# Mixing steps placed by their length in the head pairs of a fused decoder layer

### Which function is being tuned?

```python
x = layernorm(x + attention(x))      # silu(qkv), masked q k^T with decay, RMS norm, sigmoid gate, w_out
def step(carry, kv_t):               # the mixing: k = x, v = context, over the 128 tokens of a sequence
    p, q, o = carry
    no = maximum(o, u + kt); A = exp(o - no); E = exp(u + kt - no)
    y = (A * p + E * vt) / (A * q + E)
    no2 = maximum(w + o, kt); A2 = exp(w + o - no2); E2 = exp(kt - no2)
    return (A2 * p + E2 * vt, A2 * q + E2, no2), y
x = layernorm(x + mixing(x, context))
x = layernorm(x + moe(x))            # softmax gate, top 2 of 8, capacity 320, plus 0.2 * shared(x)
```

### What does the change do?

Each step of the mixing gets a place by name, so that several may share a place and a place may be empty. The exponentials become steps of their own, two steps of two operations are cut in two (`den_kept`/`den_new`, `num_kept`/`quot0`, and the product `new_kept` ahead of `num_new`). The first split of the shared tokens moves from behind the third head pair of the last group to the place behind the `places` step, in its last head pair; the split of the expert bias matrix moves to the place behind `quot3`. The steps of the last group's mixing (`LATE`) keep their units and their order.

```diff
-STEPS = ("ms sum1 stats1 x1 key0 key1 top diff keep_arg exp_args keep_arg_d exp_args_d new_terms num den den_kept "
-         "num_kept num_new quot1 quot2 quot3 mix0 mix1 x2 x2T0 x2T1 logits choice places").split()
-AT = {name: n for n, name in enumerate(STEPS)}
+PLACE = dict(ms=0, sum1=2, stats1=3, x1=4, key0=5, key1=6, top=7, diff=8, keep_arg=8, exp_args=9, keep_arg_d=10, exp_args_d=10,
+             exps=11, exps_d=12, new_terms=12, num=12, new_kept=13, den=14, den_kept=15, den_new=16, num_kept=16, quot0=17, quot1=18,
+             quot2=19, num_new=20, quot3=20, mix0=22, mix1=23, x2=24, x2T0=25, x2T1=26, logits=27, choice=28, places=29)
+STEPS = list(PLACE)
+def steps_at(place):
+    return [name for name in STEPS if PLACE[name] == place]
...
 # ScalarE
-                for n, (when, keep, new) in enumerate(((AT["keep_arg_d"], keep_e, new_e), (AT["new_terms"], keep_d, new_d))):
+                for n, (when, keep, new) in enumerate((("exps", keep_e, new_e), ("exps_d", keep_d, new_d))):
...
 # VectorE
+                if "den_new" in now:
                     link(v.tensor_tensor(keep_e[:], keep_e[:], new_d[:], ALU.add))
-                if at == AT["num_kept"]:
-                    v.tensor_tensor(mix[:], keep_d, num[:, 0:GL], ALU.mult)
-                if at == AT["num_new"]:
+                if "num_kept" in now:
+                    link(v.tensor_tensor(mix[:], keep_d, num[:, 0:GL], ALU.mult))
+                if "new_kept" in now:
+                    dve.wait_ge(s["exps_done"], 2 * m + 2)
                     link(v.tensor_tensor(diff[:], new_d[:], ctx_sb[:], ALU.mult))
+                if "num_new" in now:
                     v.tensor_tensor(mix[:], mix[:], diff[:], ALU.add)
-                for n, when in enumerate((AT["num_kept"], AT["quot1"], AT["quot2"], AT["quot3"])):
-                    if at == when:
+                for n, when in enumerate(("quot0", "quot1", "quot2", "quot3")):
+                    if when in now:
...
                 for hp in range(NP):
-                    pair(g, hp, lambda place: mixing(g - 1, PLACES * hp + place), ends=last and hp == NP - 1)
-                    if last and hp == 2:
-                        split_x2(0)
-                    if last and hp == 4:
-                        dve.wait_ge(s["sign_done"], 3)
-                        split_wu(0)
+                    def step(place):
+                        mixing(g - 1, steps_at(PLACES * hp + place))
+                        if last and PLACES * hp + place == PLACE["quot3"] + 1:
+                            dve.wait_ge(s["sign_done"], 3)
+                            split_wu(0)
+                        if last and PLACES * hp + place == PLACE["places"] + 1:
+                            split_x2(0)
+                    pair(g, hp, step, ends=last and hp == NP - 1)
```

More of the change, by code:

```diff
@@ L68 @@
 PLACES = 4
-STEPS = ("ms sum1 stats1 x1 key0 key1 top diff keep_arg exp_args keep_arg_d exp_args_d new_terms num den den_kept "
-         "num_kept num_new quot1 quot2 quot3 mix0 mix1 x2 x2T0 x2T1 logits choice places").split()
-AT = {name: n for n, name in enumerate(STEPS)}
-assert len(STEPS) <= PLACES * NP
-def steps(first, last):
-    return range(AT[first], AT[last] + 1)
+PLACE = dict(ms=0, sum1=2, stats1=3, x1=4, key0=5, key1=6, top=7, diff=8, keep_arg=8, exp_args=9, keep_arg_d=10, exp_args_d=10,
+             exps=11, exps_d=12, new_terms=12, num=12, new_kept=13, den=14, den_kept=15, den_new=16, num_kept=16, quot0=17, quot1=18,
+             quot2=19, num_new=20, quot3=20, mix0=22, mix1=23, x2=24, x2T0=25, x2T1=26, logits=27, choice=28, places=29)
+STEPS = list(PLACE)
+assert max(PLACE.values()) < PLACES * NP
+def steps_at(place):
+    return [name for name in STEPS if PLACE[name] == place]
 def wait_apart(eng, sem, value, waits):
@@ L332, in decoder_layer @@
         LATE = dict(ms=2, sum1=2, stats1=4, x1=4, key0=6, key1=6, top=6, diff=7, keep_arg=8, exp_args=9, keep_arg_d=10,
-                    exp_args_d=10, new_terms=11, num=12, den=13, den_kept=14, num_kept=15, num_new=16, quot1=17, quot2=18,
+                    exp_args_d=10, exps=10, exps_d=11, new_terms=11, num=12, den=13, den_kept=14, den_new=14, num_kept=15, quot0=15,
+                    new_kept=16, num_new=16, quot1=17, quot2=18,
                     quot3=19, mix0=21, mix1=21, x2=22, x2T0=24, x2T1=24, logits=25, choice=26, places=27)
@@ L339, in late_steps @@
         def late_steps(n):
-            return [AT[name] for name in STEPS if LATE[name] == n]
+            return [name for name in STEPS if LATE[name] == n]
         val_bank = val_ps[:].rearrange("p b c -> p (b c)")
@@ L669, in scatter, with mixing @@
                     bounds_check=E * SLOTS - 1, oob_is_err=False).then_inc(s["scattered"], 16)
-            def mixing(m, at, first_batch=False, late=False):
-                if at == AT["ms"]:
+            def mixing(m, now, place=None, first_batch=False):
+                if "ms" in now:
                     inverse_root(ROOTS * m + 1, rms[:], rms_var[:])
-                if at in (AT["stats1"], AT["mix1"]):
-                    inverse_root(ROOTS * m + (2 if at == AT["stats1"] else 3), rstd[:, 0:GB], var_eps[:, 0:GB])
-                if at == AT["quot3"]:
+                for n, when in enumerate(("stats1", "mix1")):
+                    if when in now:
+                        inverse_root(ROOTS * m + 2 + n, rstd[:, 0:GB], var_eps[:, 0:GB])
+                if "quot3" in now:
                     wait_apart(pool, s["quot_done"], m + 1, waits)
                     g_.tensor_tensor(out=mix[:], in0=mix[:], in1=keep_e[:], op=ALU.mult).then_inc(s["mix_done"], 1)
-                n = at - AT["top"]
-                if 0 <= n < K * GB and not first_batch:
-                    if n == 0:
+                if place is not None and 0 <= place - PLACE["top"] < K * GB and not first_batch:
+                    if place == PLACE["top"]:
                         wait_apart(pool, s["rows_done"], ONE + m, waits)
-                    scatter(*divmod(n, K))
+                    scatter(*divmod(place - PLACE["top"], K))
             def rest(n, lead, parts_, whole, done):
@@ L737, in step @@
                     def step(place):
-                        mixing(g - 1, PLACES * hp + place, first_batch)
+                        mixing(g - 1, steps_at(PLACES * hp + place), PLACES * hp + place, first_batch)
                         if hp == place == 0:
@@ L788, in rests_of_weights, with scatters_at @@
                         rest_w2(w, 3)
+            def scatters_at(n):
+                units = (6, 7, 8, 9, 10, 10, 11, 12)
+                return [divmod(i, K) for i in range(K * GB) if units[i] == n]
             for n in range(NB * UNITS):
@@ L802, in _ @@
                     send(BLOCKS[at - 1][1])
-                for step in late_steps(n):
-                    mixing(NG - 1, step, late=True)
+                mixing(NG - 1, late_steps(n))
+                for b, k in scatters_at(n):
+                    if (b, k) == (0, 0):
+                        wait_apart(pool, s["rows_done"], ONE + NG - 1, waits)
+                    scatter(b, k)
                 sent = n - LATE["places"] - 1
@@ L915, in turn, with mixing @@
                 m.then_inc(s[done], 1)
-            def mixing(m, at, late=False):
-                if at == AT["ms"]:
+            def mixing(m, now, late=False):
+                if "ms" in now:
                     pe.wait_ge(s["rows_done"], ONE + m)
@@ L926, in mixing @@
                     i.then_inc(s["ms_done"], 1)
-                for c, when in enumerate((AT["key0"], AT["key1"])):
-                    if at == when:
+                for c, when in enumerate(("key0", "key1")):
+                    if when in now:
                         if c == 0:
@@ L936, in mixing @@
                         turn([(turn_bank(c, late)[:, b * T:(b + 1) * T], x1[:, b, c * P:(c + 1) * P]) for b in range(GB)], "key_turned")
-                for c, when in enumerate((AT["mix0"], AT["mix1"])):
-                    if at == when:
+                for c, when in enumerate(("mix0", "mix1")):
+                    if when in now:
                         if c == 0:
@@ L945, in mixing @@
                              "mix_turned")
-                for c, when in enumerate((AT["x2T0"], AT["x2T1"])):
-                    if at == when:
+                for c, when in enumerate(("x2T0", "x2T1")):
+                    if when in now:
                         if c == 0:
@@ L953, in mixing @@
                         turn([(turn_bank(c, late)[:, b * T:(b + 1) * T], row[:, b, c * P:(c + 1) * P]) for b in range(GB)], "x2_turned")
-                if at == AT["logits"]:
+                if "logits" in now:
                     pe.wait_ge(s["x2_copied"], 2 * m + 2)
@@ L960, in mixing @@
                     i.then_inc(s["logit_done"], 1)
-                if at == AT["places"]:
+                if "places" in now:
                     pe.wait_ge(s["onehot_done"], m + 1)
@@ L1028, in _ @@
```

(59 more changed lines are left out.)

### Where does the old version spend its time?

How to read it: one execution, slowest core, us unless ns; L and a number is a source line. 1 busy time by engine, 2 the same in 40 slices (tenths; PEclk the granted TensorE clock), 3 DMA queues, 4 the chain that set the end, 5 groups by cost and what they waited for, 6 DMA issues and landing times.

```text
span 1050.3 us, 18582 instructions
## 1 busy us (share of the span) xinstructions
PE 963.0 (92%) x6524; PEld 892.4 (85%) x6528; DVE 676.2 (64%) x1175; ACT 474.5 (45%) x881; POOL 536.8 (51%) x445
## 2 busy tenths in 40 slices
PE   5799999999999999999989997989699999999960
PEld 4699998988998988998878987878699999999960
DVE  3755545679666688666898667954346655556564
ACT  4454543352333342333433343735356666566523
POOL 5675754444323473322764346966525544555453
PEclk9999999999999999999999999999889999999995
DMA  7657567675454553456544531520234333233054
GB/s 254 208 170 266 184 240 235 198 221 172 134 168 162 185 156 119 163 181 204 182 136 143 187 112 53 190 100 31 69 112 126 100 124 107 92 135 108 18 171 167
DMA packets 90510, 159.67 MB, mean 152 GB/s; under 512 B 9246, under 2 KB 41282, under 8 KB 90434
## 3 DMA queue, kind: packets, MB, share of 16 engines
q1 hardware_dynamic: 83842, 138.58, 40.1%
q0 software_dynamic: 6592, 20.08, 5.4%
HBM read 113.91 MB, written 45.76 MB: 152 GB/s over the span
## 4 chain that ended last, share of the span: by engine, by line
PE 73%; DVE 15%; issue 4%; DMA 3%; ACT 2%; POOL 1%; SPq 1%; DVEq 0%; ACTq 0%; POOLq 0%
PE proj_ps L853 19%; PE y_ps L1061 10%; PE val_ps L865 8%; PE y_ps L900 7%; PE proj_ps L1054 7%; PE mixed_ps L887 5%; PE score_ps L877 4%; PE score_ps L1054 3%; PE mixed_ps L1054 3%; PE val_ps L1061 2%; PE turn_ps L914 2%; DVE pre L1406 1%; DVE gated L1371 1%; DVE den L1442 1%; ACT square L1151 1%
## 5 line engine op out<-in xcount | busy, mean ns | idle before, releaser
L853 PE MATMUL proj_ps<-x,w_both 128*128 128x512 f32 x1152 | 295.8, 401 | 10.1 <-DVE x L1556 8.4
L853 PEld LDWEIGHTS proj_ps<-x,w_both 128*128 128x128 f32 x1152 | 209.4, 191 | 48.6 <-DVE x L1556 8.4
L710 POOL TENSOR_TENSOR sq_sum<-sq_sum,square 128x512 f32<-128x512 f32 x64 | 82.7, 1293 | 262.6 <-ACT square L1151 262.0
L691 POOL TENSOR_TENSOR w_p<-w_stage,w_p 128x512 fp32r<-128x512 f32 x72 | 102.9, 1441 | 114.1 <-ACT w_p L1179 79.1
L1061 PE MATMUL y_ps<-w_p,hid 128*128 128x256 f32 x1152 | 153.6, 285 | 2.9 <-DVE hid L1669 1.8
L1061 PEld LDWEIGHTS y_ps<-w_p,hid 128*128 128x128 f32 x1152 | 149.0, 194 | 5.8 <-issue 3.6
L1669 DVE TENSOR_TENSOR hid<-full,hid 128x320 fp32r<-128x320 f32 x128 | 83.8, 666 | 92.1 <-ACT hid L1302 91.7
L1145 ACT ACTIVATE tanh_qk<-proj_ps 128x512 f32<-128x512 f32 x128 | 75.9, 596 | 107.7 <-PE proj_ps L853 107.7
L865 PE MATMUL val_ps<-w_both,x 128*128 128x256 f32 x768 | 104.3, 285 | 6.8 <-DVE v_sb L1353 6.8
L900 PE MATMUL y_ps<-wo_both,gated 128*128 128x256 f32 (+1 forms) x768 | 106.0, 288 | 3.7 <-POOL gated L713 3.7
L900 PEld LDWEIGHTS y_ps<-wo_both,gated 128*128 128x128 f32 x768 | 98.1, 190 | 9.0 <-POOL gated L713 5.0
(11 more groups left out here) (245 smaller groups left out, 1601.5 us busy)
## 6 DMA issues: line engine op xcount, KB each, us to landing
w_both<-w_parts SPq DMA_DIRECT2D x72, 512.0 KB, 4.4
w_stage<-in_w SPq DMA_DIRECT2D x36, 512.0 KB, 4.3
w_parts<-w_both SPq DMA_DIRECT2D x24, 512.0 KB, 4.9
w_both<-w_parts SPq DMA_DIRECT2D x48, 256.0 KB, 3.3
wo_both<-wo_parts SPq DMA_DIRECT2D x24, 512.0 KB, 5.2
w_stage<-in_wp SPq DMA_DIRECT2D x24, 256.0 KB, 4.8
slot_rows<-init_row POOLq DMA_DIRECT2D x8, 650.0 KB, 5.0
rows_in<-slot_rows SPq DMA_DIRECT2D x8, 650.0 KB, 4.2
```

The lines of the kernel that those rows point to most:

```text
L691: g_.tensor_tensor(out=parts_[1], in0=whole, in1=parts_[0].bitcast(F32), op=ALU.subtract).then_inc(s[done], 1)
L853: m = nc.tensor.matmul(proj_ps[bank][:], w_slot[i][:, a:a + HD], x_parts[g][k][:, c, :], start=(n == 0), stop=(n == len(products) - 1))
```

### How long did it take before?

| what | value |
|---|---|
| time, median of three (range) | 1050.61 us (1046.98 to 1051.28) |
| profiled execution: its own time / its span | 1052.26 us / 1050.3 us |
| PE busy | 963.0 us, 92% |
| DVE busy | 676.2 us, 64% |
| ACT, POOL busy | 474.5 us, 536.8 us |
| DVE, mean of one: scans top, num, den | 2.33, 2.59, 2.61 us |
| reciprocal of a quarter | 1.74 us |
| elementwise on 1024 columns (L1419 to L1451) | 0.75 to 2.20 us |
| mask, gate (two operations of it) | 0.68, 0.69 + 0.68 us |

### Faster or slower?

| | before | after |
|---|---|---|
| median of 20 runs each (range) | 1048.61 us (1046.35 to 1051.35) | 1045.72 us (1043.08 to 1051.45) |
| profiled execution: time / span | 1052.26 / 1050.3 us | 1044.49 / 1042.6 us |
| PE, DVE, POOL busy | 963.0, 676.2, 536.8 us | 959.4, 665.1, 533.9 us |

A forecast was written before the change was run, and what follows sets the result against it. TensorE was taken as nearly the bound in the three long groups, waiting mostly for VectorE's mask. 8 us won there minus 6 us lost at the seam made net 2 us won: 1048.5 us, range 1042 to 1055.

The forecast's parts named there:

- TensorE waits for VectorE's mask, and long steps ahead of it cost: In the three long groups, TensorE waits mostly for a mask made late by long mixing steps; at most about 13 us winnable.
- 8 us won in the groups: Total gain counted over the three long groups from moving mixing steps to places where VectorE has idle time.
- 2.5 us a group: TensorE's waits in pairs 0, 3 and 4 should mostly go, some 2.5 us in each group.
- early token split: In pair 2 of the last group, the extra shared-token split of 1.9 us leaves.
- The give-back: At place 10, 3.5 us of work directly ahead of q and k should give back about 1 us a group.
- The slot step ahead of the last mask: In the last group, the slot step now ahead of the last mask costs 1.6 us, counted inside the seam's 6 us.
- 6 us lost at the seam: After the last group, loads wait for the late shared-token split, so VectorE's casts and mixing start late; about 6 us lost.
- The strongest way to the other side: New places win only 4 us and the seam costs 9, giving 1055.5 us; slower by over 0.5% was given 0.20.

### Why the prediction came out right, by terms that were off on both sides

The forecast was 1048.5 us for a kernel that had shown 1050.61 us, 2.1 us faster; measured are 2.9 us. The sign and the mechanism of both sides were right; the terms were not, and that the net came so close is luck. In what follows a group runs from one sum of squares on TensorE, at the end of a group's attention, to the next, and the seam from the last of them to the first key turn of the last mixing.

**TensorE waits for VectorE's mask, and long steps ahead of it cost: right, and the main cause.** This is what makes the kernel faster. Groups 1 and 2 lost 3.1 and 2.8 us, and TensorE's mask waits in the three groups fell from 6.3 us to a single one of 2.5 us. With only the long steps put back ahead of the second mask, the three groups took 12.0 us more (465.14 against 453.11 us), the mask waits were 8.0 us again, and the kernel took 1059.54 us, 1.13% above the kernel before.

**8 us won in the groups: mis-sized, and not even the sum of its parts.** 2.5 us a group, 1.9 us for the early token split and 1 us a group given back make 6.4 us, not 8. The 2.5 us were about right: TensorE's waits fell by 2.2 and 2.3 us in groups 1 and 2, and its busy time by another 0.8 and 0.5 us. The give-back, from 3.5 us of work put directly ahead of q and k in the third head pair, did not come: the only wait near it was 0.15 us at the scores of group 3. Groups 1 and 2 therefore won twice what the terms allowed (5.9 us against 3). Group 3 in turn did not win but lost 1.6 us.

**What was missed in group 3: the scatters.** These are the indirect transfers by which GpSimd sends token rows to the slots of the experts. They are tied to the place of the scan `top`, so moving that from 6 to 7 moved them too, and in the fourth head pair of the last group two of them, in place of one, stood ahead of GpSimd's second sum and rest of the gated values. TensorE waited 2.58 us for that rest. With the scatters alone put back one place, the wait was 0.38 us and group 3 3.5 us shorter (151.33 against 154.81 us). The line that ties them is in the change, though not in the cut shown above; I read only VectorE's places.

**The slot step ahead of the last mask: right in kind, too small at 1.6 us.** The step `places`, which works out the slots of the experts, took 2.66 us (607.68 to 610.34 us), mostly because one tiny addition in it took 1.02 us where it had taken 0.17 us. The last head pair has no projection of a next one to fill the gap, and TensorE waited 2.54 us in place of 0.78 us. With the step behind the last mask, the scatters back and the split a head pair earlier, group 3 took 148.03 us, 3.3 us less than with the scatters alone; the split alone did not shorten that group (155.0 us), so about 3.3 us is the step's price. Of these 2.1 us are the wait (2.54 against 0.45 us between these two kernels); most of the rest is the clock.

**The clock was not in the sum.** Behind both long waits TensorE's granted clock fell: to 0.72 in the 6 us behind the wait of 2.58 us, and to 0.50, which is 1.2 GHz, in the 3 us behind the last mask, where the eight multiplications by the masked scores, 1.16 us before, took 2.08 us and the output products 2.34 in place of 1.68 us. Behind the waits of 1.2 to 1.4 us in the groups of the kernel before it stayed at 1.00. The Trainium skill, page "TensorE: Matmul & The Clock Gate", section "HAM oscillation — how this bites in real kernels", describes this: a wait that is long enough lets the clock be throttled, and the next work starts at half rate. These rows agree in kind, but the section's rule asks for a longer gap than the 2.5 us here, and on that the measurement decides. Nor does the length of a wait decide alone: later in the run, where TensorE waits for the first token rows of the experts and then turns them, the clock stayed at 1.00 over the 3 us behind waits of 2.63 and 2.79 us in two profiles and was 0.50 to 0.53 behind waits of 2.71 to 3.01 us in the four others.

**6 us lost at the seam: the mechanism right, the size two to three times too large.** The loading queue waits for the split of the shared tokens, which now runs behind the last mask, and the loads of w2, for which VectorE waits, stand behind it. Without the 1.6 us of the slot step, 4.4 us were forecast and 1.8 us measured (16.62 to 18.41 us); with the split alone put one head pair earlier the 1.8 us went away (16.65 us). Two errors are in it. The loads were issued at 614.30 us, 6.2 us ahead of the last sum of squares; the forecast had them about 3.5 us ahead of it (624.5 against 626.42 + 1.6 us). At the slow clock TensorE took 9.4 us from the products of the last mask to that sum, 8.0 us before, and the loads came 3.4 us behind the start of the split (610.94 us), where the forecast had 4.5 us. And VectorE's first step of the last mixing came 3.4 us later behind that sum (4.39 against 0.98 us), of which only 1.8 us reached the key turn: before, it had then waited 2.85 us for a root from GpSimd, which was busy with other work, and now 1.33 us.

**The sum.** Measured by stretches: 5.9 us won in groups 1 and 2, 1.6 us lost in group 3, 1.8 us lost at the seam, 2.6 us net. Of the forecast, with the slot step's 1.6 us put where it fell, 6.4 us were to be won in the groups and 4.4 us of them lost again at the seam; the groups won 4.4 us and the seam lost 1.8 us, so one term was too large by 2.0 us and the other by 2.6 us, and the two nearly cancelled. With all three losses taken away together (the scatters put back, the slot step behind the last mask, the split a head pair earlier) the kernel took 1037.06 us, 1.17% below the kernel before (95% interval 0.73 to 1.60%): the new places, with the split gone from the third head pair, are worth 11 to 12 us, and the change as made kept a quarter of it. The strongest way to the other side, only 4 us won and 9 lost, did not come near. What the kernel spends behind the key turn varied by more than this net gain: 403.7 to 407.3 us in the six profiles, with the same order of work there. Much of it lies in one stretch, from the first turn of the experts' token rows to the second, which took 18.0 us in the two profiles where the clock stayed at 1.00 behind the first wait, and 19.4 to 20.7 us in the four where it fell. So the seam's 1.8 us are shown in the stretch, not in the kernel's time: in the profile with the split alone moved, the rest of the run took 2.0 us longer.

### What carries over to other kernels?

When work is moved on one engine, list everything that is tied to the moved name on the other engines and queues: here a scatter's place cost 3.5 us and a load that waits for the split of its staging tile 1.8 us, together more than the one step that was placed badly (3.3 us). A step ahead of an operation that the matrix engine waits for is free only up to the slack of that place, and the last iteration, which has no next one to fill it, has less. Where a new wait of 2.5 us on TensorE is likely, put into the range the slower work that may follow it: here it added 1.2 to 1.3 us to each of two such waits.

### What I had not expected of the hardware

TensorE's clock fell behind single waits of 2.5 us in a stretch where it had been busy otherwise: 0.72 in the 6 us behind the gated rest, 0.50 in the 3 us behind the last mask, and these two waits cost some 3.5 and 3.3 us where the profile's wait rows show 2.2 and 2.1 us more waiting. It did not fall behind every wait of that length: behind 2.63 and 2.79 us for the expert rows it stayed at 1.00 over the next 3 us.

GpSimd's subtraction of 128x512 took 3.29 us in the pair where VectorE ran the scan `den` (531.52 to 534.17 us), and 1.29 to 1.74 us in three other pairs of the group; VectorE's addition of 128x16 took 1.02 us beside GpSimd's work (607.96 to 609.23 us), and 0.17 us in the kernel before. The Trainium skill, page "SBUF — State Buffer", section "SBUF: two separate sides", says that a VectorE instruction with two inputs in SBUF and a GpSimd instruction that reads SBUF share a port pair, which the one that starts first holds for its whole length while the other is blocked. The ends of these instructions, all of them of that kind, agree with it (GpSimd's at 535.27 us, 1.1 us behind the scan's end, VectorE's at 609.26 us, at once behind GpSimd's).
